# An eight-core, two-layer adaLN kernel: C product, layernorm and router order, and a gate moved in the tail of the first layer

## The edit

The last step's C product is shared: GpSimd makes block 0 (`cmul_done`), VectorE blocks 1 to 3 (`cmul_last`), and VectorE's statistics of the early half's second layernorm move behind the gate product. On TensorE the transposes of the late half alternate with output projections; the early half's normalised chunks are transposed before the last of them, and its logits and dense products run before the late half's transposes. The LoRA products are weighted, transposed and copied out by halves. The second layer's gate vectors are computed right after the LoRA products instead of in the attention, and the gate is no longer multiplied into `x1` and `wd` on GpSimd: VectorE multiplies the sum in PSUM by it and adds the residual `xo`. The DMA of the gate's weights is issued first. Semaphore descriptions and the tile's name `x1_gated` are left out here.

```diff
@@ -506,10 +506,10 @@
 
 
             sp.wait_ge(s["out_mm"], TC)
+            sp.dma_start(wgate1[:], d["wgate"][1]).then_inc(s["ld_mod"], 16)
             load(causal[:], "causal", "ld_own")
             load(identb[:], "identb", "ld_own")
             load(wout1[:], "wout1", "ld_own")
-            sp.dma_start(wgate1[:], d["wgate"][1]).then_inc(s["ld_mod"], 16)
             load(wg[:], "wg", "ld_gateup")
             load(wu[:], "wu", "ld_gateup")
             load(wd[:], "wd", "ld_down")
...
@@ -716,7 +716,10 @@
 
             def add_state(i):
                 k, j = i // EC, i % EC
-                pe.wait_ge(s["cmul_done"], k + 1 + (j if k == STEPS - 1 else 0))
+                if k == STEPS - 1 and j:
+                    pe.wait_ge(s["cmul_last"], j)
+                else:
+                    pe.wait_ge(s["cmul_done"], k + 1)
                 for c in range(HC):
                     last = mm(ps[:, c, j * P:(j + 1) * P], st_ring[:, k % RING, j, c * P:(c + 1) * P], ident[:],
                               start=False, stop=k % NS == NS - 1 and j == EC - 1, is_transpose=True)
...
@@ -820,12 +823,13 @@
                 add_state(n)
 
 
+            y_transpose(HC, 0)
+            for c in range(1, HC):
+                y_transpose(HC + c, c)
+                out_proj(HC + c - 1, OUT_BANKS[(HC + c - 1) // 2])
             pe.wait_ge(s["scan_done"], TILES)
             ln_transpose(1, 4, 0)
-            for c in range(HC):
-                y_transpose(HC + c, c)
-            for c in range(HC, TC):
-                out_proj(c, OUT_BANKS[c // 2])
+            out_proj(TC - 1, OUT_BANKS[(TC - 1) // 2])
 
 
             def ranks_and_logits(c):
...
@@ -842,21 +846,36 @@
                     mm(ps[:, c // 2, (c % 2) * D:(c % 2 + 1) * D], hT[:, k, c * P:(c + 1) * P], wf0[:, k, 0:D],
                        start=False, stop=False)
 
+            pe.wait_ge(s["ln_h"], 1 + 2 * KC)
+            for c in range(HC):
+                last = ranks_and_logits(c)
+            pe.wait_ge(s["x_ready"], 3)
+            dense(0)
+            dense(1)
             ln_transpose(1, 0, 1)
-            for th in range(NH):
-                pe.wait_ge(s["ln_h"], 1 + KC * (th + 2))
+            pe.wait_ge(s["ln_h"], 2 + 2 * KC)
+            dense(2)
+            dense(3)
+            pe.wait_ge(s["ln_h"], 1 + 3 * KC)
+            for c in range(HC, TC):
+                last = ranks_and_logits(c)
+            last.then_inc(s["f0_mm"], 1)
+            pe.wait_ge(s["x_ready"], 4)
+            for c in range(HC, TC):
+                dense(c)
+
+
+            def lora_transpose(th):
+                pe.wait_ge(s["f0_t"], th + 1)
                 for c in range(th * HC, (th + 1) * HC):
-                    last = ranks_and_logits(c)
-            last.then_inc(s["f0_mm"], 1)
+                    last = nc.tensor.transpose(ps[:, 4 + c // HC, (c % HC) * P:(c % HC + 1) * P], ffn0_t[:, c, :], ident[:])
+                last.then_inc(s["f0_T"], 1)
+
+            lora_transpose(0)
+            lora_transpose(1)
             for c in range(TC):
-                dense(c)
-            pe.wait_ge(s["f0_t"], 1)
-            for c in range(TC):
-                last = nc.tensor.transpose(ps[:, 4 + c // HC, (c % HC) * P:(c % HC + 1) * P], ffn0_t[:, c, :], ident[:])
-            last.then_inc(s["f0_T"], 1)
-            keep_warm(6, 7)
-            pe.wait_ge(s["f0_tT"], 1)
-            for c in range(TC):
+                if c % HC == 0:
+                    pe.wait_ge(s["f0_tT"], c // HC + 1)
                 mm(ps[:, c // 2, (c % 2) * D:(c % 2 + 1) * D], ffn0_tT[:, c * P:(c + 1) * P], wlb[:, :],
                    start=False, stop=c % 2 == 1).then_inc(s["f0_lora"], 1)
 
...
@@ -880,13 +899,15 @@
                     pe.wait_ge(s["k_sb"], c - HC + 1)
                 project(c, hT[:, :, c * P:(c + 1) * P], wkvif, NKV, KV_BANKS[c % 4]).then_inc(s["v_mm"], 1)
 
-            keep_warm(11, 7)
+            pe.wait_ge(s["ld_mod"], 48)
+            mod_gates(1, [wgate1[:, k, :] for k in range(KC)], 7).then_inc(s["mod_mm"], 1)
             ln_transpose(2, 4, 0)
-            keep_warm(4, 7)
+            keep_warm(4, 5)
 
             pe.wait_ge(s["ld_attn"], 7 * 16)
             pe.wait_ge(s["ln_h"], 9)
             keys_and_values(0)
+            pe.wait_ge(s["gate_raw"], 2)
             ln_transpose(2, 4, 1)
             pe.wait_ge(s["sq_ready"], KC)
             for c in range(HC):
...
@@ -920,11 +941,6 @@
             pe.wait_ge(s["v_sb"], NK)
             nc.tensor.transpose(ps[:, 3, 2 * P:3 * P], kk[:, TC, :], ident[:])
             nc.tensor.transpose(ps[:, 2, 3 * P:4 * P], qq[:], ident[:]).then_inc(s["own_T"], 1)
-            pe.wait_ge(s["ld_mod"], 48)
-            mod_gates(1, [wgate1[:, k, :] for k in range(KC)], 6).then_inc(s["mod_mm"], 1)
-
-
-
             pe.wait_ge(s["fold_ready"], 1)
             fall = ps[:, 0, 0:NK * H]
             soft = lw[:, 3].rearrange("p c h -> p (c h)")
...
@@ -941,7 +957,6 @@
             pe.wait_ge(s["kT_ready"], 1)
             pe.wait_ge(s["qbd_ready"], 1)
 
-            pe.wait_ge(s["gate_raw"], 2)
             scores(0)
 
             pe.wait_ge(s["a_ready"], 1)
...
@@ -997,9 +1012,8 @@
             last.then_inc(s["x1_mm"], 1)
             keep_warm(5, 4)
 
-            mm(ps[:, 3, 0:D], ident[:], xo[:], start=True, stop=False)
-            pe.wait_ge(s["w_gated"], 4)
-            mm(ps[:, 3, 0:D], ident[:], x1_gated, start=False, stop=False)
+            pe.wait_ge(s["x1_sb"], 1)
+            mm(ps[:, 3, 0:D], ident[:], x1[:], start=True, stop=False)
             keep_warm(2, 4)
             pe.wait_ge(s["x1n_ready"], 1)
             for k in range(KC):
...
@@ -1017,7 +1031,7 @@
                                       start=k == 0, stop=k == KC - 1)
                     last.then_inc(s[done], 1)
 
-            pe.wait_ge(s["w_gated"], 5)
+            pe.wait_ge(s["ld_down"], 16)
             for half in range(2):
                 pe.wait_ge(s["gg_done"], half + 1)
                 for f in range(4 * half, 4 * half + 4):
...
@@ -1285,18 +1299,19 @@
                     y_out(EARLY_Y.index(i - 1), 7)
 
             nc.scalar.preload_act_table_set("sqrt_and_others")
+            for c in range(HC):
+                y_out(HC + c, c)
             act.wait_ge(s["mod_col"], 2)
             ln_root(1, 0)
             early_norm(1)
             modulate(1, 0, 0, 2, 3, 4)
-            for c in range(HC):
-                y_out(HC + c, c)
             ln_root(1, 1)
             modulate(1, 1, 0, 2, 3, 0)
             act.wait_ge(s["soft_arg"], 1)
             A(ge[:], ge[:], ACT.Exp).then_inc(s["soft_exp"], 1)
-            act.wait_ge(s["f0_T"], 1)
-            A(ffn0_tT, banks(4, 2), ACT.Copy).then_inc(s["f0_tT"], 1)
+            for th in range(NH):
+                act.wait_ge(s["f0_T"], th + 1)
+                A(ffn0_tT[:, half(th)], ps[:, 4 + th, :], ACT.Copy).then_inc(s["f0_tT"], 1)
 
 
             def root_mean_square(n, cols):
...
@@ -1326,6 +1341,8 @@
             nc.scalar.preload_act_table_set("sqrt_and_others")
             ln_root(2, 0)
             early_norm(2)
+            act.wait_ge(s["mod_mm"], 4)
+            A(gbc[:, 1].rearrange("p a f -> p (a f)"), ps[:, 7, :], ACT.Copy).then_inc(s["gate_raw"], 1)
             key_input(0, early, 0)
             ln_root(2, 1)
             key_input(0, early, 1)
...
@@ -1367,8 +1384,6 @@
             A(sg[:], ps[:, OWN_QO_BANK, QK:QK + D], ACT.Exp, scale=rown[:, 1:2]).then_inc(s["o_sb"], 1)
             act.wait_ge(s["own_T"], 2)
             A(kT[:], ps[:, 3, 2 * P:3 * P], ACT.Copy).then_inc(s["kT_ready"], 1)
-            act.wait_ge(s["mod_mm"], 4)
-            A(gbc[:, 1].rearrange("p a f -> p (a f)"), ps[:, 6, :], ACT.Copy).then_inc(s["gate_raw"], 1)
 
             act.wait_ge(s["warg_ready"], 1)
             A(wkt[:], wkt[:], ACT.Exp).then_inc(s["wk_ready"], 1)
...
@@ -1499,10 +1514,9 @@
 
             def last_times_c(k):
                 pool.wait_ge(s[f"c_row{k % RING}"], 16 * (k // RING + 1))
-                for j in range(EC):
-                    pool.wait_ge(s["scan_done"], EC * k + j + 1)
-                    states = st_ring[:, k % RING, j, :]
-                    tt(states, states, cbc[:, k % RING, :], ALU.mult).then_inc(s["cmul_done"], 1)
+                pool.wait_ge(s["scan_done"], EC * k + 1)
+                states = st_ring[:, k % RING, 0, :]
+                tt(states, states, cbc[:, k % RING, :], ALU.mult).then_inc(s["cmul_done"], 1)
 
             for k in range(STEPS):
                 if k < STEPS - 1:
...
@@ -1537,12 +1551,6 @@
                 tt(ks[:, chunks], kk[:, chunks].rearrange("p c (h n) -> p c h n", h=H),
                    over(wkt[:, chunks].unsqueeze(3), [P, HC, H, DQ]), ALU.mult).then_inc(s["ks_ready"], 1)
 
-            pool.wait_ge(s["gates_ready"], 2)
-            pool.wait_ge(s["x1_sb"], 1)
-            tt(x1_gated, x1[:], gbc[:, 1, 0, :], ALU.mult).then_inc(s["w_gated"], 1)
-            pool.wait_ge(s["ld_down"], 16)
```

(43 more changed lines are left out.)

## What the kernel has to compute

```python
# layer 0
h = layernorm(x) * (1 + ca) + sa
x = x + ga * mamba(h)            # 512 channels, 16 states, scan over 1,024 tokens:
#   s = s * exp(dt * A) + dt * h * B ;  y = sum over the 16 states of s * C
#   y = (y + h * D) * silu(gate) ;  return y @ out_proj
h = layernorm(x) * (1 + cb) + sb
x = x + gb * (h @ weight + 16 * LoRA of the top 2 of 8 experts(h))
# layer 1
h = layernorm(x) * (1 + ca) + sa
x = x + ga * attn(h)             # attn(h): x1 = h + mLSTM(rmsnorm(h)) @ w_out
#   return x1 + (silu(h2 @ w_gate) * (h2 @ w_up)) @ w_down,  h2 = rmsnorm(x1)
h = layernorm(x) * (1 + cb) + sb
x = x + gb * moe(h)              # 16 experts, top 2, and a shared one
```

## Where the time went without the edit

| what | us |
|---|---|
| median of 3 runs (lowest to highest) | 380.43 (378.44 to 381.1) |
| the profiled execution, its own time | 379.56 |
| its span, slowest core (all 8: 374.6 to 377.7) | 377.7 |
| last scan ends | 238.2 |
| gate product of the late half starts (after the last `add_state`) | 244.4 |
| last output projection ends; late half's normalised chunks done | 254.5; 258.9 |
| router logits reach VectorE; last dense product of TensorE ends | 266.15; 273.9 |
| `x1` copied out by ScalarE (0.38 us) starts | 328.99 |
| gate and up projection (L1016): its 64 matmuls start and end | 337.16; 345.3 |
| two groups of 16 of the same matmuls: the first, the second | 2.78; 1.95 |

### One profiled run, no edit

One profiled execution on the slowest core, in us unless ns is written; L12 is line 12 of the kernel. 1 busy time (PEld: TensorE's weight loads), 2 busy tenths in 40 slices (PEclk: granted clock), 3 DMA queues, 4 the chain that ended last, 5 costly groups with the idle time before them and its releaser, 6 DMA issues.

```text
span 377.7 us, 5847 instructions; the slowest of 8 cores (374.6 to 377.7 us)
## 1 busy us (share of the span) xinstructions
PE 333.8 (88%) x2222; PEld 263.0 (70%) x2222; DVE 271.2 (72%) x431; ACT 237.6 (63%) x392; POOL 192.0 (51%) x104
## 2 busy tenths in 40 slices
PE   4889698999998998879999899895998979969795
PEld 1645347977877876659888899675866636549684
DVE  1587436988999998887989989623568659742765
ACT  2684439799999999758999889233036443122421
POOL 1151100599999999999998888700000002140033
PEclk9699799999999999989999989996999998989999
DMA  6920001621121212510512110007994000000000
GB/s 129 294 98 3 0 0 8 109 57 56 30 56 57 56 62 56 211 40 30 158 53 58 39 57 0 2 0 220 303 338 164 2 0 0 3 0 0 2 2 14
DMA packets 10971, 26.11 MB, mean 69 GB/s; under 512 B 2592, under 2 KB 3232, under 8 KB 10176
## 3 DMA queue, kind: packets, MB, share of 16 engines
q1 hardware_dynamic: 10656, 25.72, 23.7%
q10 hardware_dynamic: 288, 0.03, 0.1%
HBM read 25.55 MB, written 0.20 MB: 68 GB/s over the span
## 4 chain that ended last, share of the span: by engine, by line
PE 58%; DVE 18%; ACT 13%; issue 5%; DMA 2%; POOL 2%; SPq 0%; POOLq 0%; DVEq 0%; ACTq 0%
DVE st_ring L1705 8%; PE ps L700 8%; PE ps L721 7%; ACT sw L1246 4%; ACT dA_ring L1235 4%; PE ps L736 4%; PE ps L588 3%; PE ps L873 3%; PE ps L581 3%; PE ps L627 3%; DMA wcol<-in_wcol_dram 2%; PE ps L1016 2%; PE ps L540 2%; PE ps L698 2%; PE ps L842 2%
## 5 line engine op out<-in xcount | busy, mean ns | idle before, releaser
L1498 POOL TENSOR_TENSOR st_ring<-st_ring,cbc 128x2048 f32<-128x2048 f32 x31 | 141.3, 4563 | 11.7 <-DVE st_ring L1705 6.0
L1246 ACT ACTIVATE sw<-uT,bct 128x512 f32<-128x512 f32 x120 | 85.4, 712 | 13.5 <-PE ps L700 11.7
L1235 ACT ACTIVATE dA_ring<-dt_,aneg 128x512 f32<-128x512 f32 x128 | 90.4, 711 | 0.0
L1705 DVE TENSOR_TENSOR_SCAN st_ring<-dA_ring,carry,ps 128x512 f32<-128x512 f32 x64 | 78.1, 1268 | 4.7 <-ACT dA_ring L1235 3.1
L700 PE MATMUL ps<-ident,sw 128*128 128x128 f32 x480 | 75.1, 280 | 7.0 <-DVE st_ring L1705 5.0
L721 PE MATMUL ps<-ident,st_ring 128*128 128x128 f32 x512 | 75.5, 275 | 1.8 <-POOL st_ring L1505 1.6
L1705 DVE TENSOR_TENSOR_SCAN st_ring<-dA_ring,ps 128x512 f32<-128x512 f32 x64 | 73.4, 1201 | 3.3 <-ACT dA_ring L1235 1.2
L721 PEld LDWEIGHTS ps<-ident,st_ring 128*128 128x128 f32 x512 | 60.5, 144 | 7.3 <-issue 4.0
L700 PEld LDWEIGHTS ps<-ident,sw 128*128 128x128 f32 x480 | 55.5, 144 | 14.4 <-DVE st_ring L1705 7.0
L1537 POOL TENSOR_TENSOR ks<-kk,wkt 128x512 f32<-128x512 f32 x2 | 2.6, 1322 | 57.3 <-ACT wkt L1374 57.3
L1552 POOL TENSOR_TENSOR g<-hT,g 128x512 f16<-128x512 f32 (+2 forms) x7 | 7.4, 1055 | 31.8 <-DVE g L2027 31.8
(11 more groups left out here) (326 smaller groups left out, 523.8 us busy)
## 6 DMA issues: line engine op xcount, KB each, us to landing
cbc<-c_rows SPq DMA_DIRECT2D x32, 256.0 KB, 3.2
w<-in_w_dram SPq DMA_DIRECT2D x3, 1600.0 KB, 22.6
x<-in_x_dram SPq DMA_DIRECT2D x2, 512.0 KB, 8.9
wmix<-in_win_dram SPq DMA_DIRECT2D x2, 512.0 KB, 11.5
wg<-in_wg_dram SPq DMA_DIRECT2D x1, 1024.0 KB, 9.3
wu<-in_wu_dram SPq DMA_DIRECT2D x1, 1024.0 KB, 11.3
wd<-in_wd_dram SPq DMA_DIRECT2D x1, 1024.0 KB, 14.3
dt_<-in_wcol_dram SPq DMA_DIRECT2D x1, 768.0 KB, 7.2
```

Source lines behind the costliest of these rows:

```text
L1235: A(dA_ring[:, i % (2 * EC), :], dt_[:, j, half(th)], ACT.Exp, scale=aneg[:, n, j:j + 1])\
L1246: ins = A(sw[:, k % 2, c, :], uT[:, th * HC + c, :], ACT.Copy, scale=bct[:, th * HC + c, n:n + 1])
L1498: tt(states, states, over(cbc[:, k % RING, :].unsqueeze(1), [P, EC, HT]), ALU.mult).then_inc(s["cmul_done"], 1)
L1705: V.tensor_tensor_scan(st_ring[:, r, j, :], dA_ring[:, i % (2 * EC), :], ps[:, 4 + i % 3, :], first, ALU.mult, ALU.add).then_inc(s["scan_d ...
```

## Measured

Run time went down by 0.68%.

| kernel | median us (lowest to highest, runs) | ratio to the kernel before, 95% interval |
|---|---|---|
| before | 380.43 (377.99 to 395.20, 20) | |
| changed | 386.33 (375.59 to 410.75, 20) | 0.9932 [0.9902, 0.9961] |

The change makes the kernel 0.7% faster, 2.6 us (380.43 x 0.0068). 8.0 us were forecast.

A forecast was written before the change was run, and what follows sets the result against it. The path behind the scan was taken as a relay of single engines. Gains of 4.0, 3.9 and 1.6 us less losses of 0.9 and 0.6 gave 8.0 us, so 372.4 us, between 369.3 and 375.6.

The forecast's parts named there:

- The clock in the attention: Second layer's attention: TensorE has less work before it and may run part at the lower clock, 0.3 us lost in the mean.
- Products of zeros replaced by gate products ahead of the third layernorm: Behind LoRA: the gates' earlier products replace TensorE's warming products and cost about 0.3 us.
- The rival with the clock at half: Products from 250 to 277 us and attention: new waits halve the clock, some 12 us, near 384 us; slower over 1%: 0.02.
- The GpSimd product beside VectorE's: Second layer: VectorE's 4.29 us product ended with GpSimd's wd product; similar ones take 0.42, so 3.9 us go without it.
- TensorE's faster products: Second layer: TensorE, no longer idle, runs first gate products nearer 1.95 than 2.78 us and warming ones faster, 1.6 us gained.
- The two operations added behind the sum: Second layer, before the statistics: two more 256-wide operations at 0.43 us each, 0.9 us lost.
- The gate product 2.4 us earlier: Behind the last scan: sharing the C product starts it about 2.4 us earlier, but projections still end near 254.8.
- TensorE's wait for ScalarE's normalisation: Inside the output projections: about 1.8 us of waiting, which with 0.9 us of transposes eats the gate product's gain.
- LoRA 4.0 us earlier: First layer's tail: weighted products' first half ready near 270.8, LoRA starts near 271.9 instead of 275.89, 4.0 us gained.
- The late logits: First layer's tail: they come perhaps 0.5 us earlier, at 265.6, with four dense products behind them instead of eight.
- TensorE was done before VectorE's routing: Behind the late logits: only four dense products follow instead of eight, so TensorE finishes before VectorE's routing.

## Review

### Why the prediction was wrong

The main cause of the outcome is TensorE's clock in the second layer's attention. The change moves the second layer's gate products, 1.88 us of TensorE's work, away from a place where TensorE otherwise has little to do: with them it worked 2.56 of the 2.7 us ahead of the attention's first products, without them 1.38. The granted clock then fell from 1.00 to 0.50 (from 2.4 to 1.2 GHz) and was there for 10 to 17 us in sum on each of six cores, against 3.4 us before. From the last projection to the copy of x1, the residual sum behind the attention, the kernel took 29.0 us in their mean instead of 25.2. With eight products of zeros in the old place the stretch took 25.8 us and the kernel's ratio to before went from 0.9932 to 0.9849, 3.2 us less; with only this move made in the old kernel the stretch took 29.2 us and the kernel became 6.5 us slower. The Trainium skill says, in "TensorE: Matmul & The Clock Gate", Part 1, that the array's clock gate is set by how busy the engine has been recently, and that how many products run at the low clock differs from run to run of one kernel. The two experiments agree with the first; the second is seen here between the cores of one execution, which took 27.3 to 30.9 us for one program.

Point by point:

- **The clock in the attention, "another 0.3 us in the mean".** This is the step that failed. The prediction saw that TensorE would have less work there, and priced it at a tenth of what it cost: 3.8 us in the mean, 5.8 on the worst core. It was to be read from the trace before: the stretch already held one drop to half clock, of about 3.4 us, and nearly all of its products up to the 16 that sum up the states stand on the path and nearly double at half clock (512-wide pairs from 1.12 to 2.07 us).
- **Products of zeros replaced by gate products ahead of the third layernorm, 0.3 us.** The place that receives the work cost nothing that the stretches show: where LoRA ran at full clock, it took 9.6 us from the first LoRA product to the first key projection, as before. The place that gives the work up was the one that mattered. The rival with the clock at half was named, but as one event that takes in the output projections, LoRA and the attention and ends at 384 us, not as a likely loss of 4 us in the attention alone.
- **The GpSimd product beside VectorE's, 3.9 us, and TensorE's faster products, 1.6 us.** Right: the normalisation of x1 took 0.35 us instead of 4.29, the first 16 gate products 2.02 instead of 2.78, together 5.3 us from the copy of x1 to the first down product where 5.5 were forecast. The two operations added behind the sum cost 0.9 us as forecast. With this part alone the old kernel took 374.74 us, 4.3 us less. The Trainium skill's page "SBUF — State Buffer", section "Who interferes with whom", says that VectorE and GpSimd share a pair of ports, and that with a VectorE instruction in a mode that uses it, as a `tensor_scalar` can be, whoever issues first holds it for the whole instruction and the other blocks. The trace agrees: VectorE's 4.29 us ended 0.3 us after GpSimd's 4.49 us product.
- **The gate product 2.4 us earlier, little of it at the end of the projections.** Nearly right: 2.0 us earlier (VectorE's three products took 3.01 us, one of them 1.76 beside GpSimd's block), and from the gate product to the last output projection the new order took 2.9 us longer, 0.9 us more than was gained. TensorE's wait for ScalarE's normalisation was forecast at 1.8 us and measured at 1.75. With the C product all on GpSimd in the new order the kernel took 380.41 us, by the ratios 3.0 us more than the changed kernel.
- **LoRA 4.0 us earlier.** Right on the core from whose rows it was worked out (271.86 against 275.89 us from the span's start), but that core's last scan also ended 0.6 us earlier. From the start of the last scan it was 3.0 us in the mean: the old kernel takes 38.1 us on three cores and 38.9 on three, where the clock was at half for 3.4 and for 6.8 us around the late layernorm's transposes and the logits, and the prediction used one of the slow ones. The late logits, forecast 0.5 us earlier, came 28.8 us after the start of the last scan against 28.7 before; the gain is all behind them, where TensorE was done before VectorE's routing, as forecast. And three of six cores ran LoRA at half clock, 5.41 instead of 3.72 us, which the sum did not hold. With the same tail and the products of zeros in the attention none of them did, so the tail alone does not fix this cost; what it hangs on was not isolated.

Put together: -3.0 + 0.8 + 3.8 - 5.3 + 0.9 + 0.5 = -2.3 us, where -8.0 was forecast; 3.5 of the 5.7 us between them are the attention's clock. The rest is 1.0 us less at LoRA's start, 0.8 us of LoRA at half clock, 0.5 us behind the last layernorm and 0.2 us ahead of the down projection, less the 0.3 us that the replaced products did not cost.

One thing stays open. On three of six cores of the changed kernel, and on all six with the gate products moved alone, the experts' first products also ran at half clock, 0.9 us each time. It came on four of six cores, too, with only the gate put on the sum in the old kernel, where no gate product was moved, and on one of six with the products of zeros. No run isolates what it hangs on.

### What to carry to other kernels

Before moving TensorE's work out of a stretch, add up its busy time window by window ahead of the products that stand on the path, and price the case in which the clock halves for all of them: here 1.88 us of products taken away cost 3.8 us. If the move is worth making, put products of zeros of the same length in the old place; that made 0.7% of gain into 1.5%. And where a short VectorE operation ends with a long GpSimd one beside it, as 4.29 with 4.49 us here, suspect a wait: taking the GpSimd operation off was the largest gain here.

### What the runs showed of the hardware

- A stretch in which TensorE is busy by the profile's rows can stay at the low clock: on core 2 of the changed kernel 5.59 of 6.00 and then 6.00 of 6.00 us at 0.50. There it came back during the 16 products that sum up the states; on three other cores it came back for 3.4 us before them and fell again.
- In this stretch the low clock lasted about 10, 14 or 17 us in sum on the cores of one execution, all running the same program, so they differed by 3.6 us (27.3 to 30.9) where before they differed by 0.3.
- A VectorE product of 128x512 from two SBUF operands took 1.76 us beside a GpSimd product of the same size and 0.68 and 0.72 without; GpSimd's own took 1.67 us instead of 1.25 to 1.26.
